# Attention: row maxima in PSUM, the context's product on GpSimd, four runs of sums in four batches, the last group's sums by tile

### What does this kernel compute?

```python
q = (x @ Wq.T).reshape(b, t, H, DH).transpose(0, 2, 1, 3)        # H = 32, DH = 32
k = (x @ Wk.T).reshape(b, t, HKV, DH).transpose(0, 2, 1, 3)      # HKV = 8 groups of 4 heads
v = (x @ Wv.T).reshape(b, t, HKV, DH).transpose(0, 2, 1, 3)
q = q * cos + _rotate_half(q) * sin
k = k * cos + _rotate_half(k) * sin
scores = jnp.einsum('bhgtd,bhkd->bhgtk', qg.astype(jnp.float32), k.astype(jnp.float32)) / math.sqrt(DH)
scores = jnp.where(causal[None, None, None], scores, jnp.finfo(jnp.float32).min)
attn = jax.nn.softmax(scores, axis=-1).astype(x.dtype)
ctx = jnp.einsum('bhgtk,bhkd->bhgtd', attn, v)
s = ctx.transpose(...).reshape(b, t, E) @ Wo.T
...
xn = _layernorm(x, axis=-1)
s = _L0_attn_ref(xn, L0_attn_Wq, L0_attn_Wk, L0_attn_Wv, L0_attn_Wo)
g = _silu(_L0_ffn_ref(xn, L0_ffn_qw, L0_ffn_sw, L0_ffn_bias))
x = x + s * g
```

### What was edited?

The row maxima of a group (`full`) are written into free columns of the PSUM bank of the group's last piece, and the pieces are rotated so that this piece has 128 columns. The product of the context with the inverses moves from VectorE to GpSimd; `rsum` and `cx32` get two buffers each. The tiles of a group form four runs, with a delay of each run's sums behind the scores of its own. In group 7 no tiles are added: TensorE sums every tile by itself.

```diff
 PIECES = [(i, c, TB if c < i // TT else P * (i % TT + 1), c == i // TT) for i in range(NT) for c in range(i // TT + 1)]
+PIECES = PIECES[1:] + PIECES[:1]
...
-RUN_FIRST = (0, 5, 10)
...
+RUN_FIRST = (0, 3, 7, 11)
+ADDED_GROUPS = HKV - 1
+RUN_STEPS = [g * NT + kt for g in range(ADDED_GROUPS) for kt in RUN_FIRST] + list(range(ADDED_GROUPS * NT, HKV * NT))
...
-SUMS_BEHIND = 14
-LAST_SUMS_BEHIND = 8
-INVERT_BEHIND = 7
-END_BEHIND = 14
+SUMS_BEHIND = (12, 12, 9, 10)
+INVERT_BEHIND = 9
+END_BEHIND = 12
+HIGH_BEHIND = 19
+REST_BEHIND = 21
...
-    nc.vector.reduce_max(into, bank[:, 0:width], AX.X).then_inc(c["max_taken"], 1)
-    if n % N_P == N_P - 1:
-        make_shift(nc, dve, c, g)
...
+    if n % N_P < N_P - 1:
+        nc.vector.reduce_max(into, bank[:, 0:width], AX.X).then_inc(c["max_taken"], 1)
+    else:
+        nc.vector.reduce_max(into, bank[:, 0:width], AX.X).then_inc(c["shift_made"], 1)
+        make_shift(nc, dve, c, g, bank[:, width:width + NT])
...
+def make_shift(nc, dve, c, g, full):
...
+    nc.vector.reduce_max(full[:, :], c["mpart"][:, g % 2, :, :], AX.X).then_inc(made, 1)
+    dve.wait_ge(made, 3 * g + 2)
+    nc.vector.tensor_scalar(mpair[:, 0:NT], full[:, :], -1.0 / M_UNIT, None, ALU.mult).then_inc(made, 1)
+    dve.wait_ge(made, 3 * g + 3)
+    nc.vector.scalar_tensor_tensor(out=mpair[:, NT:2 * NT], in0=full[:, :], scalar=-1.0 / M_UNIT, in1=mpair[:, 0:NT],
+                                   op0=ALU.mult, op1=ALU.subtract).then_inc(c["max_taken"], 1)
...
         def sums_at(n):
...
+            if last_tile(n) >= ADDED_GROUPS * NT:
+                return max(values_at(last_tile(n)), group_sums_at(ADDED_GROUPS - 1) + BATCH)
+            return whole_batches(banks_until(last_tile(n)) + SUMS_BEHIND[n % len(RUN_FIRST)])
...
         def _(pool):
...
+            def end_group(g):
+
+                pool.wait_ge(inverse_in, 16 * G * (g + 1))
+                pool.wait_ge(ctx_out, g + 1)
+                nc.gpsimd.tensor_tensor(cx32[:, g % 2, :], cx32[:, g % 2, :], rsum[:, g % 2, :], ALU.mult).then_inc(ctx_done, 1)
+
+            ends, rests = 0, 0
             for s in range(STEPS):
...
+                if s < ADDED_GROUPS * NT:
+                    add(s)
+                if ends < HKV - 1 and banks_until(s) >= group_sums_at(ends) + END_BEHIND:
+                    end_group(ends)
+                    ends += 1
+                if rests < HKV - 1 and banks_until(s) >= group_sums_at(rests) + REST_BEHIND:
                     rest(rests)
                     rests += 1
...
         def _(act):
             def evacuate_sums(g):
-                act.wait_ge(sums_done, (g + 1) * RUNS)
-                wait(act, ctx_done, g)
-                nc.scalar.activation(rsum[:, :], p_sum[:, :], ACT.Copy).then_inc(sums_evacuated, 1)
+                act.wait_ge(sums_done, RUNS_UNTIL[g])
+                wait(act, ctx_done, g - 1)
+                nc.scalar.activation(rsum[:, g % 2, :], p_sum[:, :], ACT.Copy).then_inc(sums_evacuated, 1)
...
-                    if n == group_sums_at(g) + 1:
+                    if n == group_sums_at(g) + 2:
                         evacuate_sums(g)
-                    if n == group_sums_at(g) + END_BEHIND + 1:
+                    if n == group_sums_at(g) + HIGH_BEHIND:
                         high(g)
...
-            def end_group(g):
-
-                dve.wait_ge(inverse_in, 16 * G * (g + 1))
-                nc.vector.tensor_tensor(cx32[:, :], cx32[:, :], rsum[:, :], ALU.mult).then_inc(ctx_done, 1)
-
-            added = POOL_STEPS
...
-                    if n == group_sums_at(g) + END_BEHIND:
-                        end_group(g)
-                while added < STEPS and banks_until(added) <= n:
-                    add(nc.vector, added)
-                    added += 1
...
             def sums(n):
...
-                pe.wait_ge(tile_added, additions(last_tile(n)))
+                if g < ADDED_GROUPS:
+                    pe.wait_ge(tile_added, ADDITIONS[last_tile(n)])
+                else:
+                    pe.wait_ge(exp_done, banks_until(last_tile(n)))
...
-        c["rsum"], c["cx32"] = sb("rsum", [P, R], F32), sb("cx32", [P, R], F32)
+        c["rsum"], c["cx32"] = sb("rsum", [P, 2, R], F32), sb("cx32", [P, 2, R], F32)
```

More of the change, by code:

```diff
@@ L65 @@
 BANKS = 3
-RUN_FIRST = (0, 5, 10)
-RUNS = len(RUN_FIRST)
-RUN_OF = [sum(f <= kt for f in RUN_FIRST) - 1 for kt in range(NT)]
-ADDITIONS = [max(kt, RUN_FIRST[RUN_OF[kt]] + 1) - RUN_OF[kt] for kt in range(NT)]
+RUN_FIRST = (0, 3, 7, 11)
+ADDED_GROUPS = HKV - 1
+RUN_STEPS = [g * NT + kt for g in range(ADDED_GROUPS) for kt in RUN_FIRST] + list(range(ADDED_GROUPS * NT, HKV * NT))
+RUN_OF = [sum(first <= s for first in RUN_STEPS) - 1 for s in range(HKV * NT)]
+RUNS_UNTIL = [RUN_OF[g * NT + NT - 1] + 1 for g in range(HKV)]
+ADDITIONS = [max(s, RUN_STEPS[RUN_OF[s]] + 1) - RUN_OF[s] for s in range(ADDED_GROUPS * NT)]
 BATCH = 4
 VALUES_BEHIND = 3
-SUMS_BEHIND = 14
-LAST_SUMS_BEHIND = 8
-INVERT_BEHIND = 7
-END_BEHIND = 14
+SUMS_BEHIND = (12, 12, 9, 10)
[3 more added lines that the diff above has]
+REST_BEHIND = 21
 FIRST_PIECES = N_P + N_P // 4
@@ L867, in take_maximum @@
     dve.wait_ge(c["max_scored"], n + 1)
-    nc.vector.reduce_max(into, bank[:, 0:width], AX.X).then_inc(c["max_taken"], 1)
-    if n % N_P == N_P - 1:
-        make_shift(nc, dve, c, g)
-def make_shift(nc, dve, c, g):
-    full, mpair, mrows, made = c["full"], c["mpair"], c["mrows"], c["shift_made"]
-    dve.wait_ge(c["max_taken"], (g + 1) * N_P)
[L877 to L883, removed]
+    if n % N_P < N_P - 1:
[4 more added lines that the diff above has]
+def make_shift(nc, dve, c, g, full):
+    mpair, mrows, made = c["mpair"], c["mrows"], c["shift_made"]
+    dve.wait_ge(made, 3 * g + 1)
+    dve.wait_ge(c["max_taken"], (g + 1) * N_P - 1)
+    nc.vector.reduce_max(full[:, :], c["mpart"][:, g % 2, :, :], AX.X).then_inc(made, 1)
[4 more added lines that the diff above has]
+                                   op0=ALU.mult, op1=ALU.subtract).then_inc(c["max_taken"], 1)
+    dve.wait_ge(c["max_taken"], (g + 1) * N_P)
     wait(dve, c["rows_in"][g % 2], 16 * G * (g // 2))
@@ L902, in attention @@
     N_BANKS = HKV * N_X
-    POOL_STEPS = STEPS - NT
     with ExitStack() as stack:
@@ L937, in by_heads @@
             return prob[:, START[kt]:START[kt + 1]].rearrange("p (i h q) -> p i h q", h=G, q=OWN)
[L939 to L943, removed]
         def last_tile(n):
-            return n // RUNS * NT + (RUN_FIRST + (NT,))[n % RUNS + 1] - 1
+            return (RUN_STEPS + [STEPS])[n + 1] - 1
         def whole_batches(banks):
@@ L955, in sums_at @@
         def sums_at(n):
-            return whole_batches(banks_until(last_tile(n)) + (LAST_SUMS_BEHIND if n % RUNS == RUNS - 1 else SUMS_BEHIND))
+            if last_tile(n) >= ADDED_GROUPS * NT:
+                return max(values_at(last_tile(n)), group_sums_at(ADDED_GROUPS - 1) + BATCH)
+            return whole_batches(banks_until(last_tile(n)) + SUMS_BEHIND[n % len(RUN_FIRST)])
         def group_sums_at(g):
[L960 to L975, removed]
+            return sums_at(RUNS_UNTIL[g] - 1)
         @block.sync
@@ L984, in invert @@
                 sp.wait_ge(sums_evacuated, g + 1)
-                sp.dma_start(sums_dram[g], rsum[0:P:DH, :]).then_inc(sums_out, 16)
+                sp.dma_start(sums_dram[g], rsum[0:P:DH, g % 2, :]).then_inc(sums_out, 16)
                 sp.wait_ge(sums_out, 16 * (g + 1))
@@ L991, in invert @@
                 for h in range(G):
-                    sp.dma_start(rsum[h * DH:(h + 1) * DH, :], inverse_dram[g][h:h + 1, :].broadcast_to([DH, R])).then_inc(inverse_in, 16)
+                    sp.dma_start(rsum[h * DH:(h + 1) * DH, g % 2, :], inverse_dram[g][h:h + 1, :].broadcast_to([DH, R])).then_inc(inverse_in, 16)
             for g in range(1, HKV):
@@ L1001, in rest, with add @@
                 pool.wait_ge(ctx_high, g + 1)
-                nc.gpsimd.tensor_tensor(cx[:, 1, g, :], cx32[:, :], cx[:, 0, g, :], ALU.subtract).then_inc(ctx_rest, 1)
-            rests = 0
-            for s in range(STEPS):
-                if s < POOL_STEPS:
-                    add(nc.gpsimd, s)
-                if rests < HKV - 1 and banks_until(s) >= group_sums_at(rests) + END_BEHIND + 2:
+                nc.gpsimd.tensor_tensor(cx[:, 1, g, :], cx32[:, g % 2, :], cx[:, 0, g, :], ALU.subtract).then_inc(ctx_rest, 1)
+            def add(s):
+                kt, first = s % NT, RUN_STEPS[RUN_OF[s]] % NT
+                k = kt - first
+                if k == 0:
+                    return
+                total = prob[:, START[first] + k * P:START[first + 1]]
+                pool.wait_ge(exp_done, banks_until(s))
+                if k == 1:
+                    pool.wait_ge(values_done, s)
+                wait(pool, tile_added, ADDITIONS[s] - 1)
+                nc.gpsimd.tensor_tensor(total, total, prob[:, START[kt]:START[kt + 1]], ALU.add).then_inc(tile_added, 1)
+            def end_group(g):
```

(43 more changed lines are left out.)

### What did one profiled run look like?

How to read it: one execution, slowest core, us unless ns; L and a number is a source line. 1 busy time by engine, 2 the same in 40 slices (tenths; PEclk the granted TensorE clock), 3 DMA queues, 4 the chain that set the end, 5 groups by cost and what they waited for, 6 DMA issues and landing times. The chain is left out here.

```text
span 599.3 us, 9223 instructions; the slowest of 8 cores (589.4 to 599.3 us)
## 1 busy us (share of the span) xinstructions
PE 499.5 (83%) x3509; PEld 239.4 (40%) x3509; DVE 443.2 (74%) x726; ACT 304.6 (51%) x440; POOL 344.9 (58%) x164
## 2 busy tenths in 40 slices
PE   0669994889589996598989898899988898596997
PEld 0545764465234442243344433334343343223443
DVE  5899999999758998377687878587876877067042
ACT  2546472386057010854657675576666676564300
POOL 1225731258041824882998999799998999901000
PEclk9979999788768886686899998898989898888999
DMA  8990149868876146520000000000000000000321
GB/s 247 308 328 35 60 128 287 283 205 209 254 206 191 43 133 157 157 81 1 1 2 19 3 3 20 1 21 2 21 2 3 19 2 20 2 20 15 126 89 53
DMA packets 26148, 56.22 MB, mean 94 GB/s; under 512 B 6108, under 2 KB 12380, under 8 KB 25848
## 3 DMA queue, kind: packets, MB, share of 16 engines
q1 hardware_dynamic: 26104, 55.63, 30.9%
HBM read 49.14 MB, written 6.41 MB: 93 GB/s over the span
## 5 line engine op out<-in xcount | busy, mean ns | idle before, releaser
L975 POOL TENSOR_TENSOR prob<-prob 128x1920 f32<-128x1920 f32 (+12 forms) x91 | 213.8, 2350 | 27.8 <-PE p_val L1116 15.9
L1038 ACT ACTIVATE prob<-p_sc,exp_scale 128x512 f32<-128x512 f32 x272 | 167.2, 689 | 76.7 <-PE p_sc L1094 43.6
L868 DVE TENSOR_REDUCE mpart<-p_max 128x1 f32<-128x512 f32 (+2 forms) x270 | 148.2, 605 | 54.1 <-PE p_max L855 38.8
L1091 PE MATMUL p_sc<-qs,ks 98*128 98x512 f16 (+3 forms) x368 | 109.3, 342 | 6.3 <-ACT prob L1038 4.3
L855 PE MATMUL p_max<-ks,qs 96*128 96x512 f16 (+2 forms) x270 | 96.7, 366 | 14.6 <-DVE mpart L868 14.5
L1116 PE MATMUL p_val<-prob,vs 128*32 128x512 f32 (+15 forms) x1024 | 79.6, 429 | 0.0
L1091 PEld LDWEIGHTS p_sc<-qs,ks 98*128 98x128 f16 x368 | 34.5, 101 | 73.7 <-ACT prob L1038 39.7
L759 PE MATMUL acc<-wg,qs 128*128 128x256 f16 x384 | 49.1, 296 | 8.6 <-ACT qs L632 4.6
L759 PE MATMUL acc<-xown,w_out 128*128 128x512 f16 x192 | 52.3, 446 | 0.0
L759 PE MATMUL acc<-qs,wg 128*128 128x512 f16 x192 | 48.4, 409 | 0.0
L829 PE MATMUL acc<-wg,xown 128*128 128x512 f16 x128 | 42.5, 460 | 6.3 <-ACT z L730 6.3
(11 more groups left out here) (110 smaller groups left out, 696.6 us busy)
## 6 DMA issues: line engine op xcount, KB each, us to landing
wg<-in_wq SPq DMA_DIRECT2D x16, 512.0 KB, 10.3
z<-in_qw SPq DMA_DIRECT2D x16, 512.0 KB, 5.8
z<-in_x SPq DMA_DIRECT2D x8, 512.0 KB, 13.7
w_out<-in_x SPq DMA_DIRECT2D x8, 512.0 KB, 18.5
pairs<-pair SPq DMA_DIRECT2D x16, 256.0 KB, 2.4
w_out<-in_wo SPq DMA_DIRECT2D x8, 512.0 KB, 14.0
ks<-pairs SPq DMA_DIRECT2D x24, 128.0 KB, 3.6
cs<-in_tables SPq DMA_DIRECT2D x5, 512.0 KB, 5.5
```

What stands on the lines that cost most here:

```text
L868: nc.vector.reduce_max(into, bank[:, 0:width], AX.X).then_inc(c["max_taken"], 1)
L975: eng.tensor_tensor(total, total, prob[:, START[kt]:START[kt + 1]], ALU.add).then_inc(tile_added, 1)
L1038: nc.scalar.activation(prob[:, b * TB:(b + 1) * TB], p_sc[n % BANKS][:, :], ACT.Exp, scale=c["exp_scale"][:, 0:1]).then_inc(exp_done, 1)
L1091: ins = nc.tensor.matmul(out, ks[0:KS, g, kt * P:(kt + 1) * P], rows, start=True, stop=not diagonal)
```

### How fast was the old version?

| | us |
|---|---|
| median of 3 runs | 596.61 (596.16 to 602.0) |
| profiled execution: its own time | 601.05 |
| profiled execution: span of the slowest core (core 4) | 599.3 |
| PE busy | 499.5 (83%) |
| DVE busy | 443.2 (74%) |
| POOL busy | 344.9 (58%) |
| ACT busy | 304.6 (51%) |

### Faster or slower?

The changed kernel took 579.61 us, the median of 4 runs (578.96 to 595.78), against 597.31 us for the kernel before, the median of four with one run measured beside it. The difference of the medians is 17.7 us. The forecast was 10 us less, so the direction was right and the size was not.

The account below looks back on a forecast made before the run. The prediction took GpSimd's work per group to bound groups 0 to 6: 13.5 us gained there (20.8 of additions less 7.3 of products), less 3 for group 7's sums, about 10 us, giving 587 us, range 579 to 595.

Parts of the forecast that it names:

- GpSimd's stretch: Groups 0 to 6, from GpSimd's first addition to its last: forecast to end 13.5 us earlier.
- the last phase: The final stage, from its first TensorE product on: forecast unchanged, 0 us.
- the way between them: From GpSimd's last addition to the first product of the last phase: forecast 3 us longer.
- VectorE's relief: VectorE loses a product, and TensorE some stalls behind the row maxima: left out, against about 0.7 us a group more sums.
- GpSimd paces groups 0 to 6: GpSimd's work per group sets the pace there: 20.8 us less additions, 7.3 us more products, 13.5 us earlier.
- Fewer additions shorten the stretch by what they take: Groups 0 to 6: twelve additions instead of thirteen take 2.97 us from each of seven groups, 20.8 us.
- The product has to go to GpSimd: The context's product on GpSimd at 1.21 us each, six in groups 0 to 6: plus 7.3 us.
- The sums by tile in group 7 cost 3 us: Group 7: 7.5 us more TensorE work, partly covered by 5.2 us of idle time and a dropped wait; charged 3 us.
- ScalarE, waiting in order for GpSimd's product: Rival: exponentials held back some 2 us in each of seven groups, 7.5 us of sums exposed: 600 us; no own chance.

### Why the gain was nearly twice the forecast

The main cause is the fourth run. It leaves twelve additions a group instead of thirteen, and GpSimd's additions fell from 213.8 to 192.2 us. When the changed kernel got its three runs back, with all else left, it took 1.006 times the time before (603.4 against 602.1 us): nothing of the gain was left. When the kernel before got four runs and nothing else, it took 0.978 of its time, two thirds of the whole gain of 3.2%. The last third needs other parts of the change beside the fourth run; how much each of them brings was not separated.

The forecast's terms, in the medians of the eight cores, missed all to the same side: GpSimd's stretch by 1.9 us, the last phase, put at nothing, by 2.2, and the way between them by 1.1. The two terms that it put at nothing, VectorE's relief and the last phase, are the steps that failed.

Point by point:

- *GpSimd paces groups 0 to 6, and its stretch shortens by 13.5 us: 20.8 of additions less 7.3 of products.* The pace was read rightly: 21.6 and 7.6 were measured, and the stretch shortened by 15.4 us. But the first term came out partly by luck. With four runs alone the additions fell by 20.3 us (214.0 to 193.7, medians of the cores); the other 1.5 came with the product leaving VectorE, and in the kernel with three runs the same move took 1.7 us off them. And fewer additions alone did not shorten the stretch by as much, as the next two points say.
- *What VectorE is relieved of was left out as small.* This step failed. The relief shortened GpSimd's additions by about 1.6 us, as just said, and with four runs it counts whether VectorE lets TensorE follow. With the product back on VectorE, behind a wait of up to 3.3 us for the inverses (the kernel before waits 1.0 us for them in all), GpSimd had 7.6 us less to do, and its stretch still grew by 5.6 us (221.5 to 227.1): within it TensorE waited 13.1 to 13.3 us for VectorE, against 3.8 in the changed kernel. In the kernel before, TensorE waited about as long (12.4 to 14.5 us) beside a GpSimd that set the pace. A wait that costs little while another engine paces can become the pace when that engine is relieved.
- *Fewer additions shorten the stretch by what they take.* With four runs alone they took 20.3 us less and the stretch fell by 7.5 only. VectorE is not what the trace shows there: TensorE waited for it less than before (6.1 to 9.0 us). GpSimd stood 11.9 to 13.6 us at the six places where a group ends and the next begins (5.3 to 6.7 before), each time behind TensorE's sums of the group's last run, and ahead of five of these (core 4) TensorE had itself stood 0.9 to 2.2 us for GpSimd. The changed kernel puts these sums two banks later and behind the next group's first values at three of the six ends, and its GpSimd stands 6.1 to 6.4 us at the six together. The forecast has no term for this order. Together with the rest of the change the stretch fell by another 7.9 us (229.4 to 221.5); the waits at the ends make up 5.6 to 7.3 us of that, and the later sums were not tried by themselves.
- *The product has to go to GpSimd.* The forecast took this for a plain cost of 7.3 us, but the product need not move: left on VectorE but three banks later than in the kernel with the 227.1 us, behind the arrival of the inverses, the kernel took 0.958 of the time before, with a stretch of 218.4 us. That kernel keeps the other parts of the change (the second buffers of sums and context, the maxima in PSUM, the delays), and which of these it needs was not tried.
- *The sums by tile in group 7 cost 3 us.* They cost 3.9: with group 7 added on VectorE again, TensorE was in the last phase 25.6 us after the last addition instead of 29.5. The net was +1.9, since four runs had shortened this stretch by 2.6 us by themselves (27.6 to 25.0).
- *The last phase was left at its length.* This step failed too: the term of zero was mis-sized, as 47.9 us became 45.7. Before, TensorE went into it after 2.9 idle us and ran its first 5 us at a granted clock of 0.50 on four of the cores and 0.66 to 0.74 on the others; after, at 1.00 on all eight, with 1.2 us idle just before. With four runs alone the phase took 45.7 us as the median of the cores, with two of the eight still slowed (47.4), and in the changed kernel with its three runs back 46.1; with group 7 added on VectorE again three of the eight were slowed. That the idle time is what lowered the clock fits these rows but was not tested by itself.
- *ScalarE, waiting in order for GpSimd's product, could give the gain back.* It waits: 8.5 us in four waits on core 4, not enough to turn the result. With three runs it was 19.5 us.

Of the 17.7 us, then, the stretch brings 15.4, the last phase 2.2, and the way to it takes back 1.9. Another 2.0 us lie ahead of the first addition; they differ from kernel to kernel where the change does not reach, and I don't count them as the change's. These are medians of the cores in one execution of each kernel; that they add up to the difference of the run times to a tenth is chance.

### What carries over to other kernels?

When an engine paces and you take work from it, ask what the other engines wait for next: with four runs alone GpSimd lost 20.3 us of additions and its stretch 7.5. Look above all at the places where two engines stand for each other in turn, and at what an in-order program puts between them (here the sums of the last run ahead of the next group's first values). An instruction that stands in order between a consumer and its producers (here a product among the row maxima) should be placed where its input has surely arrived; three banks were worth 9 us of stretch (227.1 to 218.4). And a stall of TensorE just ahead of a stage that is all matmuls may be paid a second time, in that stage's clock: here 2.2 us by the medians.

### What did the runs show of the hardware?

VectorE's product, and its scaling of the maxima, and GpSimd's additions held each other up when both worked on operands in SBUF. In the kernel with the later product, GpSimd's three additions of 1,536 to 1,280 elements take 9.80 us; where a product began within 0.1 us of the third one's start, 10.37 us (POOL, core 4):

```profile
321.89 9.80 POOL L1005 TENSOR_TENSOR prob<-prob 128x1536 f32<-128x1536 f32 x3 [0.17 <-POOL prob L1005]
...
478.43 10.37 POOL L1005 TENSOR_TENSOR prob<-prob 128x1536 f32<-128x1536 f32 x3 [0.63 <-ACT prob L1041]
```

and these are the products that lie in the same two stretches (DVE, core 4):

```profile
329.62 2.63 DVE L1065 TENSOR_TENSOR cx<-cx,rsum 128x512 f32<-128x512 f32 x1
...
485.38 0.65 DVE L1065 TENSOR_TENSOR cx<-cx,rsum 128x512 f32<-128x512 f32 x1
```

The first product began before the additions' end and took 2.63 us, until 0.6 us after that end at 331.69; the other took 0.65 us, and there the additions took 0.57 us more. With GpSimd idle it took 0.68 us (kernel before, in group 7). The Trainium skill, "SBUF — State Buffer", section "Who interferes with whom", says that a VectorE instruction with two SBUF inputs and a GpSimd instruction that reads SBUF exclude each other, the later one waiting for the whole of the other; the trace agrees. The same section names `tensor_scalar` among those that can take both ports and so exclude GpSimd; the scaling of the maxima agrees, with 174 ns from PSUM against 666 from SBUF. With its input in SBUF each of the seven that began during an addition ended 0.03 or 0.04 us after that addition (core 0); with its input in PSUM each took 174 or 175 ns while an addition went on.

GpSimd's first two additions of a group, 1,920 and 1,792 elements, took 8.40 us, 2.26 ns per element. The Trainium skill, "GPSIMD Engine Reference", section "3.1 Elementwise — side-by-side cycle accounting", has 4497 ns for an addition of 2048 elements, by an estimate from it 2.20 ns per element; the trace agrees to 3%.
